# Router logits of a transformer tower with rows as the stationary operand

**Trace summary.** The page is one execution under the profiler, slowest core; times in us unless marked ns, Lnnn a source line. Parts: engine busy times, 40 slices in busy tenths (PEclk is TensorE's granted clock), DMA queues, the critical chain, the costliest instruction groups (busy, mean ns, idle before and its releaser), DMA issues.

```text
span 932.0 us, 17832 instructions
## 1 busy us (share of the span) xinstructions
PE 899.4 (97%) x6290; PEld 874.6 (94%) x6290; DVE 712.3 (76%) x1737; ACT 329.7 (35%) x720; POOL 563.8 (60%) x602
## 2 busy tenths in 40 slices
PE   4999999999999999999999999999999999999993
PEld 3899989999999999999999999999999999999993
DVE  6576658778788788788788788788788788787772
ACT  3745742333333332332333323333333323323330
POOL 6597535466566666666666666665665666665552
PEclk9799999999999999999999999999999999999997
DMA  8900000012212212212212212212212212212212
GB/s 309 348 2 18 1 12 24 28 41 81 80 42 82 78 46 79 80 47 80 79 45 81 74 46 84 76 46 80 69 56 81 69 57 80 69 53 83 70 42 84
DMA packets 32060, 67.66 MB, mean 73 GB/s; under 512 B 4674, under 2 KB 22468, under 8 KB 31716
## 3 DMA queue, kind: packets, MB, share of 16 engines
q1 hardware_dynamic: 22516, 40.69, 11.8%
q0 software_dynamic: 9456, 25.83, 10.5%
HBM read 32.29 MB, written 34.21 MB: 71 GB/s over the span
## 4 chain that ended last, share of the span: by engine, by line
PE 94%; DVE 2%; DMA 1%; POOL 1%; issue 1%; ACT 0%; POOLq 0%; SPq 0%; DVEq 0%
PE psum L509 27%; PE psum L511 26%; PE psum L510 26%; PE psum L601 6%; PE psum L496 3%; PE psum L541 2%; DMA region<-in_w_qk 1%; PE psum L551 1%; PE psum L553 1%; PE psum L483 1%; PE psum L421 1%; PE psum L464 1%; PE psum L470 0%; DVE region L926 0%; DVE region L941 0%
## 5 line engine op out<-in xcount | busy, mean ns | idle before, releaser
L1162 POOL TENSOR_TENSOR hid_lo<-region,hid_hi 128x384 fp32r<-128x384 f32 x220 | 224.0, 1018 | 242.3 <-ACT hid_hi L771 241.6
L509 PE MATMUL psum<-xT_hi,wgu_hi 128*128 128x384 f32 x880 | 295.7, 336 | 0.0
L510 PE MATMUL psum<-xT_lo,wgu_hi 128*128 128x384 f32 x880 | 295.3, 336 | 0.0
L511 PE MATMUL psum<-xT_hi,wgu_lo 128*128 128x384 f32 x880 | 295.2, 335 | 0.0
L771 ACT ACTIVATE hid_hi<-region 128x384 fp32r<-128x384 f32 x220 | 115.6, 525 | 409.5 <-DVE region L1015 409.5
L509 PE MATMUL psum<-wdn_hi,hid_hi 128*128 128x256 f32 x660 | 192.3, 291 | 2.5 <-POOL hid_lo L1162 1.4
L511 PE MATMUL psum<-wdn_hi,hid_lo 128*128 128x256 f32 x660 | 185.8, 282 | 0.0
L510 PE MATMUL psum<-wdn_lo,hid_hi 128*128 128x256 f32 x660 | 185.6, 281 | 0.0
L509 PEld LDWEIGHTS psum<-xT_hi,wgu_hi 128*128 128x128 f32 x880 | 165.7, 188 | 0.3 <-ACT ctxT L741 0.3
L510 PEld LDWEIGHTS psum<-xT_lo,wgu_hi 128*128 128x128 f32 x880 | 165.7, 188 | 0.0
L511 PEld LDWEIGHTS psum<-xT_hi,wgu_lo 128*128 128x128 f32 x880 | 165.2, 188 | 0.0
(11 more groups left out here) (159 smaller groups left out, 1078.7 us busy)
## 6 DMA issues: line engine op xcount, KB each, us to landing
out<-region SPq DMA_DIRECT2D x20, 768.0 KB, 3.3
compact_rows<-keep SPq DMA_DIRECT2D x1, 8448.0 KB, 30.3
compact_rows<-region SPq DMA_DIRECT2D x22, 256.0 KB, 2.1
ctxT<-in_w_ffn SPq DMA_DIRECT2D x1, 4104.0 KB, 16.5
compact_rows<-region SPq DMA_DIRECT2D x22, 128.0 KB, 1.7
region<-compact_rows,out_idx POOLq DMA_INDIRECT x128, 3.3
region<-biased_rows,table_idx POOLq DMA_INDIRECT x66
region<-in_w_qk SPq DMA_DIRECT2D x1, 1024.0 KB, 7.9
```

The lines of the kernel that those rows point to most:

```text
L509: mm(o, lhs[0], rhs[0], start=start, stop=False)
L510: mm(o, lhs[0], rhs[1], start=False, stop=False)
L511: return mm(o, lhs[1], rhs[0], start=False, stop=stop)
L1162: G.tensor_tensor(hid_lo[:, slot, :], hid[:, j % 2, :], hid_hi[:, slot, :].bitcast(F32), ALU.subtract).then_inc(hlo_done, 1)
```

**Starting point.**

| What | Value |
|---|---|
| median of 3 runs | 934.67 us (934.43 to 935.17) |
| the profiled execution | 934.01 us, its span 932.0 us |
| TensorE busy | 899.4 us, 97% of the span |
| TensorE weight loads busy | 874.6 us, 94% |
| VectorE busy | 712.3 us, 76% |
| GpSimd busy | 563.8 us, 60% |
| ScalarE busy | 329.7 us, 35% |
| mean granted TensorE clock | 0.986 of full speed |
| VectorE block transpose (L974), 12 in the stretch from 400 to 500 us | mean 271 ns |
| VectorE addition after it (L976), 3 there | mean 582 ns |
| VectorE operations on 128x24 (L980), 3 there | mean 184 ns |

**Reference program.**

```python
def _layernorm(x, axis=-1, eps=1e-05):
    m = jnp.mean(x, axis=axis, keepdims=True)
    v = jnp.var(x, axis=axis, keepdims=True)
    return (x - m) / jnp.sqrt(v + eps)

h = table[pos(x)]                                   # x: 128 x 128 tokens, D = 256
h = h + attention(_layernorm(h), 16 heads)          # projection weights and biases
# feed-forward on _layernorm(h):
scores = jax.nn.softmax(x @ router_w, axis=-1)      # router_w: 256 x 8
topk_w, topk_idx = jax.lax.top_k(scores, 6)
g = jnp.einsum('td,edf->etf', x, w_gate)            # 8 experts, F = 128
u = jnp.einsum('td,edf->etf', x, w_up)
f_all = jnp.einsum('etf,efd->ted', jax.nn.silu(g) * u, w_down)
picked = jnp.take_along_axis(f_all, topk_idx[:, :, None], axis=1)
y = jnp.sum(picked * topk_w[:, :, None], axis=1)
y = y + silu(x @ ws_gate) * (x @ ws_up) @ ws_down   # shared, FS = 256
return h + y                                        # float32
```

**Modification.** The router's product is formed per tile of 128 rows. The rows are stationary, the 16 (hi and lo) or 8 (hi) router columns are moving, and hi and lo matmuls alternate within each half k of the features. The result has rows on partitions, so VectorE's block transposes and their buffer go. VectorE copies the xT_hi x wr_lo columns out of PSUM and adds the others to them. TensorE's wait before it uses that bank again is now on the addition.

```diff
@@ -517,7 +516,7 @@
                 if i == 0:
                     after(pe, xlo_done, 3 * c - 1)
                 elif i == 1:
-                    after(pe, turned, 4 * c)
+                    after(pe, r_step, c)
                 elif i in (2, 3, 4):
                     after(pe, h2_done, 3 * c + i - 1)
                 else:
@@ -547,10 +546,12 @@
                 after(pe, xlo_done, 3 * (c + 1))
                 front_free(c, 6)
                 o = front_bank(c, par, 6)
-                for k in range(K):
-                    mm(o[0:2 * E, 0:C], wr[:, k, :, :].rearrange("p a e -> p (a e)"), xT_hi[:, par, k, :], start=(k == 0), stop=False)
-                for k in range(K):
-                    last = mm(o[0:E, 0:C], wr[:, k, 0, :], xT_lo[:, par, k, :], start=False, stop=(k == K - 1))
+                for t in range(CT):
+                    rows, at = slice(t * P, (t + 1) * P), t * 2 * E
+                    for k in range(K):
+                        mm(o[:, at:at + 2 * E], xT_hi[:, par, k, rows], wr[:, k, :, :].rearrange("p a e -> p (a e)"),
+                           start=(k == 0), stop=False)
+                        last = mm(o[:, at:at + E], xT_lo[:, par, k, rows], wr[:, k, 0, :], start=False, stop=(k == K - 1))
                 last.then_inc(router_ps, 1)
 
             def block_in(c, par, j, which, done, free):
@@ -969,11 +970,10 @@
             def softmax_in(c, par):
 
                 after(dve, router_ps, c + 1)
-                logits = front_bank(c, par, 6)[0:32, 0:C].rearrange("e (t j r) -> e t j r", t=CT, j=4)
-                for j in range(4):
-                    V.transpose(turned_sb[32 * j:32 * (j + 1), :, :], logits[:, :, j, :]).then_inc(turned, 1)
-                after(dve, turned, 4 * (c + 1))
-                V.tensor_tensor(L[1], turned_sb[:, :, 0:E], turned_sb[:, :, E:2 * E], ALU.add).then_inc(r_step, 1)
+                ps = front_bank(c, par, 6)[:, 0:CT * 2 * E].rearrange("p (t a e) -> p t a e", a=2, e=E)
+                V.tensor_copy(L[0], ps[:, :, 1, :]).then_inc(r_copy, 1)
+                after(dve, r_copy, c + 1)
+                V.tensor_tensor(L[1], ps[:, :, 0, :], L[0], ALU.add).then_inc(r_step, 1)
                 after(dve, r_step, c + 1)
                 V.tensor_reduce(lmax, L[1], axis=AX.X, op=ALU.max).then_inc(r_order, 1)
                 after(dve, r_order, R * c + 1)
```

More of the change, by code:

```diff
@@ L230, in tower @@
         cmp = part(region, 5520, 2, CT * E * E)
-        turned_sb = part(region, 5904, CT, 32)
         stats = small[:, 0:18].rearrange("p (t s) -> p t s", s=6)
@@ L293, in tower @@
         xn_done, xT_ps, xhi_done, xlo_done = sem("xn_done"), sem("xT_ps"), sem("xhi_done"), sem("xlo_done")
-        router_ps, turned, lmax_done, tanh_done, weight_done = (
-            sem(n) for n in ("router_ps", "turned", "lmax_done", "tanh_done", "weight_done"))
+        router_ps, r_copy, lmax_done, tanh_done, weight_done = (
+            sem(n) for n in ("router_ps", "r_copy", "lmax_done", "tanh_done", "weight_done"))
         r_step, r_order = sem("r_step"), sem("r_order")
```

**After the run.** New time over old: 1.0087, so slower.

The kernel became slower: 942.89 us (942.68 to 943.78, 4 runs) against 934.92 us (934.43 to 935.53, 4 runs), a ratio of 1.0087 with a 95% interval of 1.0069 to 1.0104. That is 8.0 us more. The profiled execution took 942.74 us.

A forecast was written before the change was run, and what follows sets the result against it. TensorE was taken to bound the kernel; twelve 0.11 us load intervals, 1.32 us against 0.69, gave 0.63 us more a chunk, 13.9 us over 22 chunks, nearly all on the chain: 948.5 us, between 944.5 and 951.5.

The forecast's parts named there:

- The router's cost: Router matmuls on TensorE: twelve load intervals, 1.32 us against 0.69 before, 0.63 us more a chunk, 13.9 us over 22 chunks.
- the forecast's twelfth: Last of twelve 0.11 us intervals on TensorE: the next expert load no longer hides under a long router matmul.
- The rival that two loads overlap: TensorE's router: loader overlaps two loads, intervals about 0.055 us, 0.66 us a chunk, kernel 933.5 us; no chance of its own.
- The step that failed: Chunk loop: VectorE's work, some 1.3 us less, is off the path, as no wait of TensorE ends on it.
- the 0.58 us of VectorE's addition: VectorE in each chunk: the old addition, taken as 582 ns, gives way to one of the 184 ns kind.
- the 1.3 us saving: VectorE in each chunk: four 271 ns transposes and a 582 ns addition replaced by a copy and a 184 ns-kind addition.

**Why the prediction was wrong.**

**What set the time.** The kernel became 8.0 us slower, where 13.9 us were forecast. The router costs TensorE 0.64 us more a chunk, and waits of TensorE for VectorE, 0.29 us a chunk on average, went away at the same time. Two kernels without these waits show the first number: with the old matmuls and the new VectorE work the mean chunk is 35.07 us, with the whole change 35.71 us. The second is 35.36 us before less 35.07 us. (The mean is over the 20 chunks from the second router to the last. Before, 18 of them take some 35.33 us and two take 35.62, with a further wait ahead of a transpose; both kinds of wait are gone after.) The sum: 22 x 0.643 = 14.2 us lost, 20 x 0.285 = 5.7 us won, 0.8 us won in the first chunk (a wait of 1.4 us became 0.6); 7.7 us, where 8.0 were measured.

**What this sum leaves out.** That it comes so near is in part luck. The two profiled executions differ by 8.7 us: 7.6 us from the first router to the last matmul, as the sum says, 0.6 us less ahead of the first router, and 1.7 us more behind the last matmul. There the last store before the closing row fetches took 3.50 us in place of 1.80, and in the longer one a 16 KB fetch of instructions (1.06 us) lay among its packets. The trace of the kernel with new matmuls and old transposes has the same fetch and the same delay, and the other three traces have neither. No run was made to show that the fetch is the cause, or that other executions of the kernel have it.

**The router's cost was predicted rightly, and for the right reason.** Forecast were 0.11 us for each of twelve loads of 128 columns, 0.63 us more a chunk; measured were 0.112 us between the starts of two router matmuls and 0.64 us more a chunk. Eleven such intervals stand in the router, and the expert matmul behind it holds the chain 0.10 us longer than usual, as the forecast's twelfth. With 64 columns loaded in place of 128, the interval fell from 0.112 to 0.058 us and the kernel from 942.9 to 928.4 us. The Trainium skill, "TensorE: Matmul & The Clock Gate", section "LDWEIGHTS (loading the stationary operand)", puts a load at columns / 1.2 ns, an estimate of 107 and 53 ns for the two; the trace agrees, with some 5 ns on top. The rival that two loads overlap did not come about.

**The step that failed:** that VectorE's work is off the path because no wait of TensorE in the loop ends on it, so that TensorE's 14 us more would reach the kernel's time nearly in full. In each of the 20 chunks TensorE waited about 0.24 us, 12 us after the router, for VectorE's last addition of the chunk before, which empties a PSUM bank. The list of waits and the chain did not name VectorE for it: the wait stood at the weight load, as one that "issue" ends. The page of the profile had a sign of it: the loads of the down projection were idle 11.0 us, "issue" 8.5 us. With the old matmuls and only the shorter VectorE work, the kernel takes 927.7 us, 0.6% faster than before (0.9939, 0.9919 to 0.9959). With only the new matmuls it takes 943.5 us, 9.4 us more than the kernel before beside it and not some 14. The prediction also took the 0.58 us of VectorE's addition for the addition's own time; it takes 0.18 us when GpSimd's subtraction is over (new matmuls, old transposes), so 0.4 us of the 1.3 us saving was a delay beside GpSimd, and one like it came back on a later operation (0.18 us became 0.51).

**How a shorter start of the softmax moves a bank that comes free 8 us later.** It does not do so by its length: between the two VectorE has to wait for TensorE again (0.67 us before its second expert product). It goes by GpSimd. VectorE's first expert product of the chunk comes earlier in relation to TensorE, so GpSimd's first subtraction and the row fetch behind it do too. GpSimd's second subtraction, which had to wait for that fetch, now starts 1.2 us after the second expert product in place of 1.7. VectorE's comparison sum, an addition with both operands in SBUF, ends only some 0.2 us after that subtraction: 1.44 us before, 1.06 us after, while a neighbour on the same 192 columns, which meets no such subtraction, takes 0.36 us. The Trainium skill, "SBUF — State Buffer", section "Who interferes with whom", says that a VectorE instruction with two SBUF inputs contends with a GpSimd instruction that reads SBUF, and that the order of issue decides which one blocks. The traces agree on the contention (0.36 us against 1.06 and 1.44). On the order they agree in the five other kernels, where from the second chunk on the sum starts some 0.3 us after the subtraction. In the kernel before they do not: in 20 chunks the sum is shown to start some 0.2 us ahead of the subtraction (429.36 and 429.55 us), and still it is the sum that lasts until the subtraction is over.

**What showed the link.** With nothing changed but GpSimd's fetches, put one expert block later, that sum fell to 1.06 us and the wait at this place was gone. The kernel was 1.2% slower all the same, as the same collision arose 20 us into the chunk with another VectorE operation (0.39 us became 1.45 us), and TensorE then waited twice in each chunk, for a bank and ahead of a transpose (mean chunk 35.99 us, against 35.07 us without waits).

**The two halves do not add.** With the new matmuls and the old transposes the wait was gone too (943.5 us, mean chunk 35.74 us): TensorE's longer router alone shifts it by enough against GpSimd. So the wait cannot be put down to VectorE's saving alone; old matmuls with old VectorE work is the only one of the four combinations that has it. The wait ahead of a transpose in two of the 20 chunks stayed with the new matmuls alone and went with the new VectorE work alone. The first chunk's wait for GpSimd's subtraction fell from 1.4 to 0.6 us with either half, and with GpSimd's fetches one block later it is 0.1 us, so it too hangs on GpSimd's order; it was not followed further.

**What to carry to other kernels.**

With short moving operands (here 16 and 8 columns) TensorE's pace was the load's, 0.112 us for 128 columns and 0.058 us for 64: count loads times their columns, and let the operand with few columns be the stationary one when the other is long. An idle weight load marked "issue" in a loop that is called bound by TensorE can be a hidden wait, as 8.5 us of it were here (1.8 us after); ask which buffer it needs before any other engine is called off the path. Where several engines mesh this closely, a shift of half a microsecond can open or close a wait elsewhere in the loop, so the halves of a change have to be run apart, and their sum not assumed.

**What the runs showed of the hardware that was not expected.**

- A VectorE addition of 128x24 elements took 0.18 us alone and 0.58 us (1.16 us in one kernel for a similar one) when GpSimd's 1.84 us subtraction was under way; it ended with that subtraction. With one of its two operands in PSUM the addition took 0.18 us although the subtraction was under way. An operation on three columns took 1.45 us beside another subtraction, and 0.17 us at its shortest in the same trace. These lengths say nothing of the operation, only of what GpSimd was doing.
- The first expert matmul behind the twelve short ones held the chain for 0.22 us in place of 0.12, with loads of 128 columns and with loads of 64 alike (422.30 to 423.54, then 0.22; 418.57 to 419.21, then 0.22). Behind the transposes of the kernel before, the starts of the first two such matmuls are 0.20 us apart as well (410.21 and 410.41 us). In all of these the expert matmul has a load of its own of 128 columns, and in front of it no long matmul under which that could hide; this would account for it, but no run varied it.
